# Transposed softmax probabilities: the first chunk copied by VectorE, and three weight transfers of the first FFN issued later

**Trace summary.** One profiled execution on the slowest core, in us unless ns is written; L12 is line 12 of the kernel. 1 busy time (PEld: TensorE's weight loads), 2 busy tenths in 40 slices (PEclk: granted clock), 3 DMA queues, 4 the chain that ended last, 5 costly groups with the idle time before them and its releaser, 6 DMA issues.

```text
span 3310.0 us, 59238 instructions; the slowest of 8 cores (3300.6 to 3310.0 us)
## 1 busy us (share of the span) xinstructions
PE 3070.3 (93%) x21456; PEld 1641.7 (50%) x21456; DVE 1564.0 (47%) x3741; ACT 1286.1 (39%) x2265; POOL 342.5 (10%) x473
## 2 busy tenths in 40 slices
PE   5885899999999999999999999999999999988886
PEld 3552354545454545454545454545454555454562
DVE  4776535353534443444444443534353535245675
ACT  2563233434343434343434252424342424241461
POOL 3104201010101010101010101010101010003201
PEclk9998899999999999999999999999999999999999
DMA  9537753352425152615160607060707070406626
GB/s 200 79 72 179 148 80 59 57 73 46 68 48 85 35 75 41 96 23 89 27 107 12 98 19 117 2 111 6 118 1 115 5 115 4 84 34 181 114 37 207
DMA packets 125224, 253.87 MB, mean 77 GB/s; under 512 B 16528, under 2 KB 35600, under 8 KB 124944
## 3 DMA queue, kind: packets, MB, share of 16 engines
q0 software_dynamic: 109616, 205.55, 37.8%
q1 hardware_dynamic: 15328, 44.54, 4.0%
HBM read 396.85 MB, written 25.17 MB: 127 GB/s over the span
## 4 chain that ended last, share of the span: by engine, by line
PE 86%; DVE 4%; issue 3%; ACT 3%; DMA 2%; POOL 0%; SPq 0%; DVEq 0%; ACTq 0%; POOLq 0%
PE psF L909 27%; PE psF L875 27%; PE psF L855 13%; PE psT L832 4%; PE psF L717 3%; PE psO L817 2%; PE psF L691 2%; PE psF L893 2%; PE psO L631 2%; ACT PT_sb L1340 2%; DMA xc<-x 1%; PE psF L658 1%; DVE X L1090 1%; PE psF L605 1%; DMA xc<-xs 1%
## 5 line engine op out<-in xcount | busy, mean ns | idle before, releaser
L909 PE MATMUL psF<-ln_fm,Q_sb 128*128 128x512 bf16 (+3 forms) x5120 | 1003.7, 347 | 19.5 <-ACT P_sb L1381 18.6
L875 PE MATMUL psF<-ln_fm,M_sb 128*128 128x512 bf16 x4096 | 886.7, 379 | 0.0
L909 PEld LDWEIGHTS psF<-ln_fm,Q_sb 128*128 128x128 bf16 x5120 | 464.8, 98 | 432.5 <-issue 36.0
L875 PEld LDWEIGHTS psF<-ln_fm,M_sb 128*128 128x128 bf16 x4096 | 400.5, 98 | 481.6
L1363 ACT ACTIVATE Q_sb<-psF,u_sb 128x512 bf16<-128x512 f32 x512 | 351.7, 687 | 733.5 <-PE psF L875 514.7
L1206 DVE TENSOR_REDUCE mxv<-psF 128x1 f32<-128x512 f32 (+2 forms) x234 | 237.7, 1031 | 655.1 <-PE psF L909 654.5
L1381 ACT ACTIVATE P_sb<-psF,nmx 128x1024 bf16<-128x1024 f32 (+7 forms) x384 | 329.8, 862 | 367.5 <-DVE nmx L1221 312.8
L855 PE MATMUL psF<-wk_sb,wq_sb 128*128 128x512 bf16 x2048 | 452.6, 380 | 1.4 <-ACT ln_fm L1256 1.4
L1340 ACT ACTIVATE PT_sb<-psT 128x1024 bf16<-128x1024 bf16 (+7 forms) x384 | 297.1, 774 | 362.3 <-PE psT L832 362.3
L552 POOL DMA_DIRECT2D nat<-wkqv x256 | 136.2, 542 | 1985.4 <-DVE nat L1122 1983.4
L855 PEld LDWEIGHTS psF<-wk_sb,wq_sb 128*128 128x128 bf16 x2048 | 197.2, 98 | 233.9 <-issue 4.6
(11 more groups left out here) (107 smaller groups left out, 2105.3 us busy)
## 6 DMA issues: line engine op xcount, KB each, us to landing
nat<-wkqv POOLq DMA_DIRECT2D x256, 256.0 KB, 7.1
wq_sb<-wqT POOLq DMA_DIRECT2D x15, 2048.0 KB, 20.1
wk_sb<-wkT POOLq DMA_DIRECT2D x15, 2048.0 KB, 31.5
X<-f POOLq DMA_DIRECT2D x12, 1024.0 KB, 17.1
X<-f POOLq DMA_DIRECT2D x4, 2048.0 KB, 25.2
f1x<-f POOLq DMA_DIRECT2D x4, 2048.0 KB, 22.6
bq_row<-bkqv POOLq DMA_DIRECT2D x16, 512.0 KB, 24.8
bk_row<-bkqv POOLq DMA_DIRECT2D x16, 512.0 KB, 4.7
```

The source lines that it names most:

```text
L875: i = e.matmul(bank(b), M_sb[:, 1024 * c + 128 * jb: 1024 * c + 128 * (jb + 1)], ln2_fm[:, 2048 * c + 512 * ts: 2048 * c + 512 * (ts + 1)] ...
L909: i = e.matmul(bank(b, kw), Q_sb[:, 2048 * c + 128 * qb: 2048 * c + 128 * (qb + 1)], ln2_fm[:, 2048 * c + 512 * i2: 2048 * c + 512 * i2 + kw],
```

**Timings so far.**

| what | value |
|---|---|
| time, median of 3 runs | 3311.54 us (3307.88 to 3559.05) |
| the profiled execution: its own time | 3311.69 us |
| its span, slowest core | 3310.0 us (cores 3300.6 to 3310.0) |
| PE busy | 3070.3 us (93%) |
| DVE busy | 1564.0 us (47%) |
| ACT busy | 1286.1 us (39%) |
| PE's share of the chain that ended last | 86% |
| copies psT to PT_sb on ACT (L1340) | x384, 297.1 us, mean 774 ns |
| turning (L832) on PE | x2176, 184.4 us, 46.4 us of waits before |

**Task.**

```python
def ffn(x, controller, f1, bias, f2):
    grouped = x.reshape(B, g, t, d)
    logits = jnp.einsum('bgtd,des->bgtes', grouped, controller) + tie
    perm = (logits == jnp.max(logits, axis=-3, keepdims=True)).astype(x.dtype)
    dispatched = jnp.einsum('bgtd,bgtes->bgesd', grouped, perm)
    inner = jax.nn.relu(jnp.einsum('bgesd,desf->bgesf', dispatched, f1) + bias)
    intermediate = jnp.einsum('bgesf,esfd->bgesd', inner, f2)
    out = jnp.einsum('bgesd,bgtes->bgtd', intermediate, perm)
    return out.reshape(B, L, d)

def attn(x, Wkqv, bkqv, Wp, bp):
    y = jnp.einsum('bnd,hde->bhne', x, Wkqv) + bkqv[None, :, None, :]
    k, q, v = y[..., :Dm], y[..., Dm:2 * Dm], y[..., 2 * Dm:]
    A = jnp.einsum('bhnd,bhmd->bhnm', q, k) / jnp.sqrt(jnp.float32(Dm))
    A = jax.nn.softmax(jnp.where(mask[None, None], A, -jnp.inf), axis=-1)
    sa = jnp.einsum('bhnm,bhmd->bnhd', A, v).reshape(Bm, Nm, Dm)
    return sa @ Wp + bp

x = x + 0.5 * ffn(layernorm(x), controller, f1, bias, f2)
x = x + attn(layernorm(x), Wkqv, bkqv, Wp, bp)
x = x + 0.5 * ffn(layernorm(x), controller, f1, bias, f2)
```

**Modification.** In a long step VectorE (`turned` in `attn_dve`) copies the first chunk of 1024 columns and counts it on a new semaphore `v_tp`; ScalarE copies the second chunk of a long step and the only one of a short step. In VectorE's program the copy stands ahead of the row maximum of an odd step, and for the last long step of a head between the casts of M. TensorE waits on `v_tp` ahead of the second chunk and ahead of the product with the values. In the first FFN the transfers f1(1) are issued at token block 12 (before: 6), f2(1) behind the fourth logits (before: at block 10) and f2(2) behind f1(2) (before: ahead of it).

```diff
--- before.py
+++ after.py
@@ -208,6 +208,7 @@
         v_v = sem("v_v")
         v_nm = sem("v_nm")
         v_o = sem("v_o")
+        v_tp = sem("v_tp")
 
         a_own = sem("a_own")
         a_inv = sem("a_inv")
@@ -468,28 +469,30 @@
                     load_f1(0)
                 if n in (1, 3):
                     load_f2(0, n // 2)
-                if n == 6:
+                if n == (12 if f == 0 else 6):
                     load_f1(1)
-                if n == 10:
-                    if f == 1:
-
-                        e.wait_ge(p_av, NSTEP)
-                        e.wait_ge(p_sa, H)
-                        e.wait_ge(v_nat, 16 * H)
-                    load_f2(1 if f == 0 else 2, 0)
-                    load_f2(1 if f == 0 else 2, 1)
+                if f == 1 and n == 10:
+
+                    e.wait_ge(p_av, NSTEP)
+                    e.wait_ge(p_sa, H)
+                    e.wait_ge(v_nat, 16 * H)
+                    load_f2(2, 0)
+                    load_f2(2, 1)
 
             e.wait_ge(p_lg, 4 * (f + 1))
             e.memset(inner[:], 0.0).then_inc(g_z, 1)
             if f == 1:
 
                 e.wait_ge(p_pj, 16)
-            load_f2(2 if f == 0 else 1, 0)
-            load_f2(2 if f == 0 else 1, 1)
+            load_f2(1, 0)
+            load_f2(1, 1)
 
             e.wait_ge(p_t, 32 * (f + 1))
             e.wait_ge(g_ca, 16 * (f + 1))
             load_f1(2)
+            if f == 0:
+                load_f2(2, 0)
+                load_f2(2, 1)
             load_f2(3, 0)
             e.wait_ge(p_f1, 16 * f + 12)
             load_f1(3)
@@ -807,7 +810,8 @@
             def values(k):
 
                 c0 = 64 * ((k // 16) % 2)
-                e.wait_ge(a_tp, TURNED[k + 2])
+                e.wait_ge(a_tp, k + 2)
+                e.wait_ge(v_tp, k // 2 + 1)
                 if k > 0:
 
                     e.wait_ge(v_o, k)
@@ -824,9 +828,11 @@
 
                 first_, n = chunks_of(k)[x]
                 e.wait_ge(a_ex, piece_of(k, first_ + n - 1))
-                if k + x > 0:
-
-                    e.wait_ge(a_tp, TURNED[k] + x)
+
+                if x == 1:
+                    e.wait_ge(v_tp, k // 2 + 1)
+                elif k > 0:
+                    e.wait_ge(a_tp, k)
                 o = 1024
                 for i2 in range(n):
                     i = e.transpose(psT[:, o + 128 * i2: o + 128 * (i2 + 1)],
@@ -1152,6 +1158,13 @@
                     e.tensor_scalar_mul(stg[:, c0: c0 + 64], psO[:, 64 * j: 64 * (j + 1)],
                                         lsum[:, 8 + m + j: 9 + m + j]).then_inc(v_o, 1)
 
+            def turned(k):
+
+                if k >= 4:
+                    e.wait_ge(p_av, k - 3)
+                e.wait_ge(p_tp, TURNED[k] + 1)
+                e.tensor_copy(PT_sb[k % 4][:, 0: 1024], psT[:, 1024: 2048]).then_inc(v_tp, 1)
+
             for h in range(H):
                 for ib in range(8):
                     for jh in range(2):
@@ -1159,6 +1172,8 @@
                         e.wait_ge(p_m, 16 * h + n + 1)
                         e.tensor_copy(M_sb[:, 1024 * ib + 512 * jh: 1024 * ib + 512 * (jh + 1)],
                                       bank((FIRST["M", 8 * h + ib] + jh) % 6)).then_inc(v_m, 1)
+                    if h > 0 and ib == 1:
+                        turned(16 * h - 1)
                     if h > 0 and ib == 2:
                         outputs(16 * h - 4)
                     if h > 0 and ib == 5:
@@ -1199,6 +1214,8 @@
                     kw = 128 * (qb + 1) - 512 * (nb - 1)
                     m0 = 8 * (k % 2)
                     nv = 0
+                    if p >= 3 and p % 2 == 1:
+                        turned(k - 2)
                     if nb > 1:
                         e.wait_ge(p_s, SCORES[k] + nb - 1)
                     for i0, n in runs(FIRST["S", k], nb - 1, 8):
@@ -1222,6 +1239,7 @@
                                            t, t, ALU.subtract, ALU.add).then_inc(v_nm, 1)
                     if p >= 5 and p % 2 == 1:
                         outputs(k - 5)
+            turned(NSTEP - 1)
             outputs(NSTEP - 4)
             outputs(NSTEP - 2)
 
@@ -1334,11 +1352,10 @@
 
                 if k >= 4:
                     e.wait_ge(p_av, k - 3)
-                for x, (first_, n) in enumerate(chunks_of(k)):
-                    e.wait_ge(p_tp, TURNED[k] + x + 1)
-                    o = 1024
-                    e.activation(PT_sb[k % 4][:, 128 * first_: 128 * (first_ + n)],
-                                 psT[:, o: o + 128 * n], AF.Copy).then_inc(a_tp, 1)
+                first_, n = chunks_of(k)[-1]
+                e.wait_ge(p_tp, TURNED[k + 1])
+                e.activation(PT_sb[k % 4][:, 128 * first_: 128 * (first_ + n)],
+                             psT[:, 1024: 1024 + 128 * n], AF.Copy).then_inc(a_tp, 1)
 
             def turned_outputs(g):
                 for j in range(2):
```

**Effect.** The kernel now needs 0.52% less time.

The change makes the kernel a little faster. In 28 runs beside 28 of the kernel before, the medians are 3315.66 us and 3329.25 us, and the ratio is 0.9948 (95% interval 0.9931 to 0.9965), that is 17 us less, 11.6 at the least. Every ratio here leaves out the executions in which the cores of a die got a clearly lower clock. The other times fall into two groups for either kernel. In the lower group the medians are 10.9 us apart (3311.0 us before, 3300.2 after), in the upper 12.1 us (3329.0 and 3316.9); 17 of 22 runs of the kernel before are in the upper group, and 10 of 20 of the kernel after. In the profiled execution the span of the slowest core went from 3310.0 to 3295.9 us.

The account below looks back on a forecast made before the run. TensorE, busy 93% of the span, was taken to set the end; 3311.5 us less 13 from shorter waits before turns, with some lost to new VectorE delays, gave 3301 us, range 3291 to 3321.

Parts of the forecast that it names:

- The copy takes VectorE 0.69 us, as for half as many f32 elements: Attention, first chunk of a long step: 1024 two-byte elements pass two at a time, 0.33 us less than now; 7 in 10.
- The rival of one element at a time: Attention: the copy takes 1.22 us, three waits grow 0.2 to 0.4 us each, exponentials are held back; 3325 us.
- Three waits of TensorE in a head shrink by 0.33, 0.33 and 0.15 us, 13 us in all: Attention, TensorE's waits before a turn behind first-chunk copies: 0.8 us less a head, 13 us in 16 heads.
- ScalarE's relief gives nothing: Attention: taking the first-chunk copy off ScalarE gains nothing in itself, since its queue costs nothing; only the copy's length counts.
- The later row maxima can be borne by the exponentials: Attention, last four long steps: row maxima come about 1 us later, bearable as the exponentials are turned two steps later.
- The later weight transfers give 0 to 2 us: First FFN: issuing the weight transfers later gains 0 to 2 us; no wait before a token block's turn names a transfer.

Follow-up runs that it names:

- the slow copy: Against the kernel before: VectorE writes the first chunk as a product with ones, one element at a time, weight transfers at their old places; 1.0063 of the kernel before.
- the transfers alone: Against the kernel before: the three weight transfers of the first FFN issued late, all copies left on ScalarE; 1.0010 of the kernel before.
- the copy alone: Against the kernel before: VectorE's copy as in the change, the weight transfers at their old places; 0.9947 of the kernel before, medians 3294.78 and 3310.92 us.

**Why the prediction was right on the attention, and what it missed around it.**

The forecast was 3301 us from 3311.5, 10.5 us less, and held the direction and the time in its range; the timed ratio of 0.9948 (0.9931 to 0.9965) makes it 17 us, the medians of the stages 10.5 us. The main cause of the gain is that the copy of a long step's first chunk is shorter on VectorE: 691 ns against 1.02 us on ScalarE. The attention is 12.6 us shorter for it (2482.8 us against 2495.4, the cores within 0.7 us of each other), with the late transfers or without them. With the same copy drawn out to 1224 ns, on the same engine and at the same place, the attention took 2522.5 us.

- *The copy takes VectorE 0.69 us, as for half as many f32 elements (held likelier, 7 in 10).* Right: 691 ns, 128 times. The rival of one element at a time, 1.22 us, did not come. Brought about by a product with ones in place of the copy (1224 ns), it made the kernel 0.63% slower, some 21 us (13 to 28). The forecast had put it at 13.5 us, from longer waits and exponentials held back; the runs showed longer waits (63.3 us ahead of a turn), no more waits for exponentials, and in four or five heads a lower granted clock of TensorE behind the longest wait.
- *Three waits of TensorE in a head shrink by 0.33, 0.33 and 0.15 us, 13 us in all.* Right in place and size: 0.39 became less than 0.1, 0.82 became 0.50 and 1.26 became 1.09 us. The waits ahead of a turn fell from 46.4 to 34.7 us, those for a bank of scores from 18.6 to 17.6. The price of the change's own additional wait of TensorE ahead of each product with the values was left out: with one such wait more, on a count long reached, the attention took 2485.2 us in place of 2482.8. That is 19 ns for each of 128 on average, but the trace shows it as gaps of 0.2 to 0.4 us ahead of 13 or 14 of these products on each core, most often the next to last of a head.
- *ScalarE's relief gives nothing.* Right: it was busy 131 us less (1286.1 to 1155.3), and with the same relief and the slow copy the kernel lost.
- *The later row maxima can be borne by the exponentials.* Right within the heads: TensorE's waits for exponentials ahead of a bank of scores did not grow. At the very end of the attention, where no next head follows, it failed once: there the copy ahead of the last row maximum lengthened TensorE's wait from 1.47 to 3.14 us.
- *The later weight transfers give 0 to 2 us.* This step failed. They cost 5 to 7 us: with them alone the first product of M began at 353.9 us in place of 347.8, and at 347.8 to 349.6 us in every kernel with the old transfers. The forecast asked only whether some data came too late or too early, and the tables of waits named no transfer. It did not ask what runs on the DMA engines at the time to which the transfers are moved. There TensorE's own instructions are fetched, while before the engines were idle from 146 to 150 us. With the late transfers TensorE stands idle for 2.4 to 4.5 us a core between equal matmuls, and each of these gaps ends 1.1 to 1.6 us after a packet of its instructions has landed; before, no core has a gap over 0.2 us there. The rest of the 5 to 7 us was not isolated. The token pass ended at 106.8 us with the change and at 105.6 with the transfers alone, but at 104.5 to 105.6 us with the old transfers, so it tells little.
- *Nothing was forecast for the last FFN, whose code is the same.* It is 5 us shorter (334.1 us against 339.0). The change puts 128 instructions more of TensorE in front of it, and the fetches fall at other matmuls: the kernel before, with 128 idle waits put in, had 333.9 us there, and the copy alone with 128 more on top (256 in all) was back at 338.6 us. The idle gaps at the fetches account for about half of this; the other half follows the position too, by a way that was not isolated.

So the sum came out near by luck as well: two terms that were missing or wrong, 7 us lost in the first FFN and 5 gained in the last, nearly cancel. With the copy alone the median span of the cores was 3288.4 us against 3293.6 us with the full change; by the timed ratios (0.9947 and 0.9948) the two can't be told apart.

**What to carry to other kernels.**

Where an engine waits on a buffer that another empties, and the other starts on it at once, look at the length of the emptying instruction, not at how busy its engine is: compare the two engines' durations for that very shape and type. A transfer moved to an idle DMA stretch isn't free even when no data comes late, as the instructions of the engine that sets the time are fetched on the same DMA engines; look for "issue" gaps there. And a stage whose code is unchanged can move by some us when instructions are added in front of it: pad the old kernel by as many before crediting the change.

**What the runs showed of the hardware that wasn't expected.**

- Gaps of TensorE of 0.8 to 3.1 us (core 3) inside a series of equal matmuls, marked "issue", at fixed instruction positions that return when 256 instructions are added. Each ends 1.1 to 1.6 us after a 16 KB packet of instructions has landed. In one busy DMA stretch the gap was 2.93 us (98.4% of the 16 engines taken by data), and with idle DMA engines such a fetch left no gap. The packet itself took about as long in either (0.92 and 1.32 us).
- Behind waits of 1.63 us the granted clock fell to 1.2 GHz for a short stretch in four or five heads of 16; behind those of 1.09 us at the same place, with the fast copy, it fell in none before the attention's end. Why in these heads and not in the others was not isolated. On core 3 TensorE needed 9.3 us more busy time over the attention, 6.6 of it in the products of M behind that wait (429.2 us against 422.6).
- A fulfilled wait in TensorE's program costs: 128 of them lengthened the attention by 1.1 us in the kernel before and by 2.4 us in the one with the fast copy, there as gaps of 0.2 to 0.4 us ahead of 13 or 14 of the products (3.0 to 3.4 us a core in all).
